# A transformer block: the first batch's k transfers are begun by ScalarE instead of the sync engine

## What was changed

For attention 0 alone (batch 0's self attention) the sync engine skips k's 12 transfers, and ScalarE begins them at the same places of the plan, with the same waits for the three parts and the same semaphores counted up. q's 14 transfers, and all of the later batches, stay with the sync engine.

```diff
@@ sync engine, items dq1, dk1, dq2, dk2
                         dst = (q_stack if name[0] == "q" else k_stack)[n % 2][part]
+
+                        if n == 0 and name == "k1":
+                            continue
@@ ScalarE
+                    elif name == "dk1" and blike == 0:
+                        for p_, ready in ((0, hi), (1, mid), (2, lo)):
+                            act.wait_ge(ready["k1"], HC)
+                            for r, which in enumerate(PARTS["k"]):
+                                if which == p_:
+                                    act.dma_start(k_stack[0][part][r * HD:(r + 1) * HD, :, :],
+                                                  parts["k"][part * P // 2:(part + 1) * P // 2, p_].rearrange("p c t -> p (c t)")
+                                                  ).then_inc(stack_loaded["k1"][part], 16)
```

## The computation

```python
x = layer_norm(hidden_states, ln1_g, ln1_b)
qkv = x @ c_attn_w + c_attn_b
q, k, v = jnp.split(qkv, 3, axis=-1)
a = _attn_core(split_heads(q), split_heads(k), split_heads(v), causal_bool=True)   # 16 heads of 16
hidden_states = merge_heads(a) @ attn_proj_w + attn_proj_b + residual
q = layer_norm(hidden_states, lnx_g, lnx_b) @ q_attn_w + q_attn_b
k, v = jnp.split(encoder_hidden_states @ x_kv_w + x_kv_b, 2, axis=-1)
a = _attn_core(split_heads(q), split_heads(k), split_heads(v),
               extra_bias=scorer_logits, tril_diag2_additive=True)
hidden_states = residual + merge_heads(a) @ x_proj_w + x_proj_b
h = gelu(layer_norm(hidden_states, ln2_g, ln2_b) @ fc_w + fc_b)
return residual + (h @ mlp_proj_w + mlp_proj_b)
```

## Baseline

| | before |
|---|---|
| median time, us | 1183.64 (1183.34 to 1186.01, 3 runs) |
| span of the profiled execution, us | 1181.9 |
| TensorE busy | 1050.8 us, 89% |
| VectorE busy | 795.3 us, 67% |
| ScalarE busy | 605.6 us, 51% |
| DMA queue q1: packets, MB, share of 16 engines | 57908, 76.00, 41.0% |
| k_stack transfers from parts_k | x192, 128.0 KB each |

### One profiled run, no edit

How to read it: one execution, slowest core, us unless ns; L and a number is a source line. 1 busy time by engine, 2 the same in 40 slices (tenths; PEclk the granted TensorE clock), 3 DMA queues, 4 the chain that set the end, 5 groups by cost and what they waited for, 6 DMA issues and landing times.

```text
span 1181.9 us, 20170 instructions
## 1 busy us (share of the span) xinstructions
PE 1050.8 (89%) x7104; PEld 631.7 (53%) x7104; DVE 795.3 (67%) x1898; ACT 605.6 (51%) x1154; POOL 447.1 (38%) x818
## 2 busy tenths in 40 slices
PE   5677889898899999998899999999899997898877
PEld 2244545464566545674466645674466644564545
DVE  3557657877866877667867777767876777565223
ACT  1135445556654575446654565545654574456422
POOL 5213434535443523435344533435342424224120
PEclk9778989999999999999999999999999999999989
DMA  6893376372344536262254536263253411400000
GB/s 179 102 147 67 90 124 95 54 99 31 60 63 70 72 56 91 38 92 46 53 71 69 73 50 97 38 87 51 47 77 64 61 54 37 60 15 2 9 9 18
DMA packets 58007, 77.28 MB, mean 65 GB/s; under 512 B 11813, under 2 KB 32373, under 8 KB 57846
## 3 DMA queue, kind: packets, MB, share of 16 engines
q1 hardware_dynamic: 57908, 76.00, 41.0%
HBM read 17.45 MB, written 4.19 MB: 18 GB/s over the span
## 4 chain that ended last, share of the span: by engine, by line
PE 61%; DVE 13%; ACT 10%; issue 5%; DMA 5%; SPq 3%; POOL 2%; DVEq 0%; POOLq 0%; ACTq 0%
PE dense L564 17%; PE dense L558 14%; PE pv_out L638 11%; PE scores L624 8%; DVE row_max L842 5%; PE max_scores L604 5%; PE dense L552 3%; DMA k_stack<-parts_k 3%; PE max_scores L607 3%; SPq L523 2%; ACT probs L731 2%; ACT inner L757 2%; DVE rest_k L875 1%; ACT parts_q L753 1%; DVE max_parts L851 1%
## 5 line engine op out<-in xcount | busy, mean ns | idle before, releaser
L731 ACT ACTIVATE probs<-scores 128x512 f32<-128x512 f32 (+3 forms) x768 | 381.0, 530 | 313.9 <-PE scores L624 310.0
L842 DVE TENSOR_REDUCE row_max<-max_scores 128x1 f32<-128x512 f32 (+6 forms) x1024 | 443.9, 481 | 125.3 <-PE max_scores L607 123.6
L1010 POOL TENSOR_SCALAR_AFFINE_SELECT probs<-probs 128x256 f32<-128x256 f32 x512 | 217.9, 444 | 487.1 <-ACT probs L731 486.0
L624 PE MATMUL scores<-q_stack,k_stack 101*128 101x512 bf16 (+6 forms) x1024 | 269.5, 305 | 32.5 <-ACT probs L731 23.2
L604 PE MATMUL max_scores<-k_stack,q_stack 99*128 99x384 bf16 (+5 forms) x768 | 215.3, 281 | 21.8 <-DVE row_max L842 15.4
L607 PE MATMUL max_scores<-k_stack,q_stack 127*128 127x128 bf16 (+2 forms) x1024 | 185.8, 222 | 0.0
L638 PE MATMUL pv_out<-probs,v_ones 128*32 128x512 f32 (+6 forms) x2048 | 167.2, 444 | 0.0
L564 PE MATMUL dense<-mlp_w,inner 128*128 128x256 f32 x512 | 124.0, 389 | 10.0 <-DVE rest_k L875 4.5
L624 PEld LDWEIGHTS scores<-q_stack,k_stack 101*128 101x128 bf16 x1024 | 89.2, 98 | 79.4 <-ACT probs L731 44.4
L607 PEld LDWEIGHTS max_scores<-k_stack,q_stack 127*128 127x128 bf16 x1024 | 92.4, 100 | 69.5 <-issue 37.1
L604 PEld LDWEIGHTS max_scores<-k_stack,q_stack 99*128 99x128 bf16 x768 | 75.9, 99 | 96.7 <-issue 46.3
(11 more groups left out here) (86 smaller groups left out, 1202.3 us busy)
## 6 DMA issues: line engine op xcount, KB each, us to landing
q_stack<-parts_q SPq DMA_DIRECT2D x192, 128.0 KB
k_stack<-parts_k SPq DMA_DIRECT2D x192, 128.0 KB, 6.3
x_in<-in_x SPq DMA_DIRECT2D x8, 512.0 KB, 8.7
x_in<-in_ctx SPq DMA_DIRECT2D x8, 512.0 KB, 9.2
hidden<-in_x SPq DMA_DIRECT2D x8, 512.0 KB, 6.2
out_y<-hidden SPq DMA_DIRECT2D x32, 128.0 KB, 1.7
k_stack<-inner SPq DMA_DIRECT2D x6, 208.0 KB
q_stack<-max_rows SPq DMA_DIRECT2D x64, 8.0 KB
```

The lines of the kernel that those rows point to most:

```text
L624: last = pe.matmul(scores[:, part % EXP_BANKS, c0:c0 + w], keys[0:KALL, head, kb * P:(kb + 1) * P], queries[0:KALL, head, q0:T], start=Tru ...
L731: nc.scalar.activation(probs[:, head % (2 * GH), c0:c0 + w], scores[:, part % EXP_BANKS, 0:w], ACT.Exp, scale=SCALE).then_inc(exp_done, 1)
L842: last = nc.vector.tensor_reduce(row_max[:, g % 2, c:c + 1], max_scores[:, part % MAX_BANKS, c0:c0 + W[q]], AX.X, ALU.max)
L1010: nc.gpsimd.affine_select(out=v, in_=v, compare_op=ALU.is_ge, fill=0.0, base=q0 - kb * P + LAST[at.kind], pattern=[[0, 2], [1, P]], channe ...
```

## Measured

Run time stayed within half a per cent, up by 0.33%.

| | before | after |
|---|---|---|
| median time, us | 1183.91 (1183.34 to 1186.01, 6 runs) | 1187.99 (1186.92 to 1191.68, 6 runs) |
| ratio, 95% interval | | 1.0033 (1.0021 to 1.0045) |
| span of the profiled execution, us | 1181.9 | 1185.2 |
| TensorE busy, us | 1050.8 | 1049.8 |
| DMA: MB moved, packets | 77.28, 58007 | 77.28, 58007 |

What follows compares the result with a forecast made beforehand. The prediction took the full DMA engines, not sync engine issuing, as the bound before the first scores. About 4 us lost at ScalarE's q activation, less idle time, left 1 to 3, likeliest 1.5 at the end: 1185 us, range 1178 to 1190.

Steps and rivals of the forecast that it cites:

- the likeliest case: At the kernel's end, after later work's slack: 1.5 us lost, of 1 to 3 us on the path to the first maxima's transpose.
- the engines are full, not the sync engine: Before the first scores: DMA share 1.05 to 1.07, so removing some 7.6 us of sync engine issuing removes no byte.
- All of the halves: First q and k transfers into the stacks: with two queues sharing the engines, all land near 51 to 52 us.
- the first q and k halves still land near 38 to 39: Before the first score matmul: sharing two queues, the first halves of q and k arrive near 38 to 39 us.
- q's second half late, and ScalarE's activation waiting for it: ScalarE's q activation at 46.85 us: q shares evenly with k, ends near 51, and the activation loses about 4 us.
- a wait behind it took part of the loss up: ScalarE's k split after the q activation: its 2.75 us of earlier idle time leaves 1 to 3 us lost at the transpose.
- some of the later work has slack: Work after the first maxima's transpose: some of it has slack, so 1.5 us lost at the end is likeliest.
- The other side: First transfers: two queues overlap packets better, landing times shrink by a fifth, 5 us earlier, 1178.5 us; faster by over 0.3%: 0.27.

## Afterwards

### Why the prediction was right, and where it was not

**The time.** 1185 us was forecast, 1178 to 1190, and 1187.99 us was measured: in the range, slower as forecast, but by 4.1 us over the kernel before, where the likeliest case had 1.5. The 0.33% lies just above the bound of 0.3%, with an interval (0.21% to 0.45%) that contains it. That the size came this near is partly luck: the forecast took its loss from a wait that was not the one that made it.

**The main cause of the 4.1 us** is the order of service on shared DMA engines. TensorE's first score matmul needs the first halves of q and k. Before, one queue served them ahead of both second halves, and they were in at 38.6 us. After, the sync engine has nothing between q's two halves, and begins the second at 26.8 us; it is served side by side with k's first half, which lands at 43.5. The first matmul moved from 38.75 to 43.57. The counterpart was run: with 19 instead of 12 transfers on ScalarE's queue, but the first halves served ahead of the second ones and the context's load behind them, the kernel took 0.9996 of the time before (0.9984 to 1.0007).

**Right: the engines are full, not the sync engine.** The prediction argued from a DMA share of 1.05 to 1.07 between 25 and 50 us that beginning transfers earlier brings no byte home earlier. After, the share is 1.06 to 1.09 in the same stretches, and the rate until k's first half has landed is 116 GB/s against 118. Taking 7.6 us of issuing from the sync engine gained nothing. All of the halves were forecast to be in near 51 to 52 us; the last k transfer, begun at 34.5, landed 19.0 us later, at 53.5.

**Wrong: "the first q and k halves still land near 38 to 39".** This is the step that failed: the overlap of k's first half with q's second half was left out. k's first half was let share with q's first half only, as if the sync engine would then stop; but the diff lets it go straight on to q's second half. The half landed 4.9 us later, 43.5 instead of 38.6. Counted in packets, 317 more of the second halves than before were served within the wait, 4.1 us at the rate of before, and a rate 4% lower adds the rest. With only the order of the sync engine's own queue changed to q, q, k, k, no second queue and no ScalarE, the first matmul was at 46.8 us and the kernel took 1.0067 of the time before.

**Wrong as the cause here: q's second half late, and ScalarE's activation waiting for it.** The forecast took its loss from this wait. ScalarE's q activation did move, from 46.85 to 51.15 us, but its 13.18 us of idle time ended with TensorE's dense product, which stands behind the late first scores in TensorE's program, and not with a transfer. q's second half was not as late as the forecast's 51 us: of the 101 packets of q's queue from 47 to 50 us, 97 were of the load behind it. So the time of the activation was close to the forecast for another reason. The mechanism exists: with k's second half alone on ScalarE's queue the activation waited for q's transfer until 52.72 us.

**Right in direction: a wait behind it took part of the loss up.** Before, ScalarE's k activation waited for the last k transfer until 52.40 us. After, it comes at 55.26 and waits for TensorE, so of 4.8 us at the first matmul 3.3 remained at the first maxima's transpose (54.00 to 57.27). Some 0.5 of the 1.5 us went earlier: the four matmuls of TensorE's next dense product took 3.73 us before and 3.22 after. The granted clock is 0.50 of full speed (1.2 GHz) from 46 to 47 us before and 1.00 (2.4 GHz) from 47.1, behind this product; after, it is 0.50 until 50.3 and 1.00 from 50.4, within it.

**Wrong: that some of the later work has slack.** None showed. The 3.3 us at the transpose are 3.3 us at the end of the profiled execution (1181.9 to 1185.2). The chain that ended last led through the first batches' stacks to the end, and its longest pieces stand 3.3 to 3.7 us later all along it. Two of them before:

```profile
78.52 12.55 DMA k_stack<-parts_k
...
1109.28 26.41 issue
```

and after:

```profile
81.91 12.48 DMA k_stack<-parts_k
...
1112.53 26.41 issue
```

The other kernels agree: where the transpose was later by 7.0, 4.5, 4.8, 2.6 and 0.4 us than before, the median time was longer by 6.5, 4.6, 5.3, 2.6 and -0.1 us.

**The other side did not come.** Two queues might have overlapped their packets better; they moved 116 GB/s where one moved 118. The Trainium skill's page "SBUF — State Buffer", section "Door 1: The DMA port swizzle", says that a DMA's bandwidth depends on how many SBUF ports its partitions reach, and gives about 109 GB/s as the limit of the four ports of partitions 0 to 15. Each of these transfers writes 16 partitions of a stack, and the 116 to 118 GB/s are a little above the page's figure. The loads of weights onto all 128 partitions, from 3 to 8 us of the profile before, ran at 385 GB/s with a DMA share of 1.03, which agrees. But those loads come from another memory, and two transfers side by side need not write the same 16 partitions. So this case does not show that the ports are why a second queue moved no more.

**Not the cause: ScalarE's queue or its time.** With only k's first half on ScalarE the loss was there in full (1.0057), with only the second half there too (1.0055), in the second case on transfers that the sync engine had begun itself, in the order of before. When the second halves were held back until k's first had landed, that half came over ScalarE's queue in time and the first matmul was at 38.83 us; the time was still 1.0030 of before, since the engines ran at a share of 0.43 between 35 and 40 us and k's second half then landed at 54.9 instead of 52.3.

### What to carry to other kernels

Where the DMA engines were full, as here, a second issuing queue was no speed-up but a change of order: ask what will now be served beside the transfers that the next instruction waits for, and count it in packets. The order of a single queue can be doing work that nobody wrote down. Before moving transfers to another engine, look at the DMA share of the stretch (here 1.07) and at the time to landing (13.9 us for a transfer begun every 0.64 us); both said beforehand that issuing was not the limit. Holding the rival transfers back with a wait repaired the first landing here but opened a gap in the DMA engines (a share of 0.43 for 5 us, and 1.0030 of the time); leaving to one queue everything behind q's first half, in the order of before, had no such gap (0.9996). The best that any order of these transfers reached was the time of before.

### What the runs showed of the hardware that was not expected

- The queue that was added served nothing for its first 3 us. k's first transfer was begun on it at 25.69 us, and from 25.7 to 28.6 us the record has packets of the sync engine's queue alone:

```profile
DMA packets 204, 0.34 MB, mean 116 GB/s; under 512 B 40, under 2 KB 40, under 8 KB 204
...
q1 hardware_dynamic: 204, 0.34, 104.6%
```

- So k's first transfer gained nothing from the empty queue: it took 6.5 us to land, and the one on the sync engine's queue before 6.4, although the latter stood behind all of q's first half. With k's first half alone, its second half alone, or 19 transfers on ScalarE's queue the first took 6.5 us too. Why is open; it is not the loss, since the kernel with 19 transfers has it and lost nothing.
- From 25.6 to 30 us the sync engine's queue had 247 packets and ScalarE's 62, which is this late start; from 30 to 35 us they had 209 and 206. The Trainium skill's page "DMA: Bandwidth & Descriptors", section "Queues, rings and completion order", has each DMA engine take turns between its queues packet by packet. The second stretch agrees; in the first, one of the two queues had nothing to serve for most of the time.
- While two engines were beginning transfers, single ones took longer to begin: 1.51 us for ScalarE's longest against a median of 0.76 among its first six, and q's second half took the sync engine 5.26 us for six instead of 3.76. No run shows a loss from this.
